# One-core transformer megakernel: delta products of the scan one chunk earlier, row factors and bias rows made one stage earlier

**Profile.** The page is one execution under the profiler, slowest core; times in us unless marked ns, Lnnn a source line. Parts: engine busy times, 40 slices in busy tenths (PEclk is TensorE's granted clock), DMA queues, the critical chain, the costliest instruction groups (busy, mean ns, idle before and its releaser), DMA issues. The chain is left out here.

```text
span 1493.2 us, 42827 instructions
## 1 busy us (share of the span) xinstructions
PE 1253.8 (84%) x18024; PEld 941.2 (63%) x18024; DVE 976.2 (65%) x2162; ACT 753.7 (50%) x1455; POOL 490.8 (33%) x463
## 2 busy tenths in 40 slices
PE   2999767766795899779975899999999997799998
PEld 2888622222574677667745677777787776666665
DVE  1999678998797699757734454545455554266666
ACT  1676567774595687556663343444344342222222
POOL 2556435674113356434410222332322422000000
PEclk9999968889799699979987898999899998599999
DMA  7000000000000000000020000000000000000001
GB/s 230 17 16 16 2 11 0 1 0 1 0 1 1 26 19 17 2 2 2 2 57 1 2 3 4 4 3 4 3 3 3 4 3 3 12 17 16 23 17 39
DMA packets 21502, 21.95 MB, mean 15 GB/s; under 512 B 2960, under 2 KB 20032, under 8 KB 20928
## 3 DMA queue, kind: packets, MB, share of 16 engines
q1 hardware_dynamic: 19872, 18.65, 4.3%
q10 hardware_dynamic: 1440, 0.57, 0.1%
HBM read 16.53 MB, written 2.10 MB: 12 GB/s over the span
## 5 line engine op out<-in xcount | busy, mean ns | idle before, releaser
L1915 DVE TENSOR_TENSOR m_masked<-m_lower,all_pack_cst 128x1024 f32<-128x1024 f32 x64 | 78.1, 1220 | 99.6 <-PE m_lower L1702 99.6
L2081 PE MATMUL s_up<-s_xT,s_expert_weights 128*128 128x512 f32 x272 | 130.0, 601 | 0.0
L1829 POOL TENSOR_TENSOR m_q_factors<-all_pack_cst,m_c 128x512 f32<-128x512 f32 x16 | 16.8, 1049 | 312.3 <-DVE m_c L1892 312.3
L973 PE MATMUL b_y_bank<-b_states_c,all_pack_cst 128*128 128x512 f32 x128 | 79.4, 722 | 42.3 <-DVE b_states_c L927 40.9
L2054 ACT ACTIVATE s_gates<-s_up,s_expert_weights 128x512 f32<-128x512 f32 x68 | 46.7, 687 | 131.3 <-PE s_up L2081 131.3
L1794 ACT ACTIVATE m_inverse_T<-m_change 128x512 f32<-128x512 f32 x64 | 38.2, 597 | 121.7 <-PE m_change L1690 121.7
L733 POOL TENSOR_TENSOR b_inverse_u<-b_inverse,b_sqrt_delta_x 128x512 f32<-128x512 f32 x64 | 79.6, 1273 | 49.8 <-ACT b_inverse L802 49.3
L2108 PEld LDWEIGHTS s_down<-s_down_weights,s_gated 128*128 128x128 f32 x544 | 71.2, 191 | 33.1 <-issue 31.1
L2161 DVE SCALAR_TENSOR_TENSOR s_gated<-s_up,s_expert_weights,s_gates 128x512 f32<-128x512 f32 x68 | 51.0, 750 | 61.8 <-ACT s_gates L2054 61.7
L1639 PE MATMUL m_front<-m_hT,all_pack_w_e 128*128 128x128 f32 x512 | 88.9, 323 | 2.4 <-DVE m_q_products L1903 1.2
L1702 PE MATMUL m_lower<-m_inverse,m_k_products 32*128 32x64 f32 x2048 | 73.8, 279 | 10.8 <-ACT m_outT L1801 5.7
(11 more groups left out here) (434 smaller groups left out, 3324.2 us busy)
## 6 DMA issues: line engine op xcount, KB each, us to landing
s_expert_weights<-in_experts_dram SPq DMA_DIRECT2D x17, 193.5 KB, 2.4
all_pack_w_e<-in_w_e_dram SPq DMA_DIRECT2D x1, 2056.0 KB, 17.6
a_context<-in_ctxT_dram SPq DMA_DIRECT2D x16, 128.0 KB, 2.2
dc_context<-in_ctxT_dram SPq DMA_DIRECT2D x16, 128.0 KB, 2.2
all_pack_w_d<-in_w_d_dram SPq DMA_DIRECT2D x1, 1408.0 KB, 14.0
all_pack_w_c<-in_w_c_dram SPq DMA_DIRECT2D x1, 1026.0 KB, 10.1
turned_rows<-all_x_tiles SPq DMA_DIRECT2D x4, 256.0 KB, 3.0
all_residual_tiles<-turned_rows SPq DMA_DIRECT2D x4, 256.0 KB, 4.7
```

Of the source, the lines that this page charges most:

```text
L973: pe.matmul(yp[:, s // NSTATE % 2, :], k.c["ident"], hc[:, s % 4, :], start=False, stop=s % NSTATE == NSTATE - 1).then_inc(added, 1)
L1915: dve.tensor_tensor(Ym[:, :, :, :], Yp[:, :, 0:256].rearrange("p q (g n) -> p q g n", n=64), k.c[f"lvl{l}"].unsqueeze(1).unsqueeze(1).to_b ...
L2081: mm = pe.matmul(up[:, c % 2, h, :], w[p % 2]["fc1"][:, h * F1:(h + 1) * F1], xT[:, chunk(c)], start=True, stop=True)
```

**Starting point.**

| what | us |
|---|---|
| time, median of 3 runs (lowest to highest) | 1492.69 (1483.35 to 1495.61) |
| profiled execution, its own time | 1495.0 |
| its span in the trace | 1493.2 |
| granted TensorE clock, mean of the span | 0.919 |
| TensorE matmul / VectorE / ScalarE / GpSimd busy | 1253.8 / 976.2 / 753.7 / 490.8 |
| first instruction of experts, dc, ds, feed-forward | 373.02 / 485.16 / 635.20 / 757.28 |
| last of the three clearing memsets of dc, of ds ends | 487.15 / 637.19 |
| first turns of experts' input on TensorE, fourth ends | 376.61, 383.66 |
| bias row of dc, of ds on TensorE, second half | 487.62 to 490.41 / 637.66 to 639.23 |
| scan, 200 to 308 us: VectorE waits for GpSimd's `b_inverse_u` | 16.9 in 7 waits, longest 4.0 |

**Computes.**

```python
x = x + L0_xattn(layernorm(x), ctx, mask)   # conv attention, 16 heads, 256 keys a tile
x = x + L0_attn(layernorm(x))               # selective scan: delta = clamp(softplus(xn @ W_delta + b)); 16 states
x = x + L0_ffn(layernorm(x))                # 4 experts, the best two weighted, layer norm at the end
x = x + L1_xattn(layernorm(x), ctx, mask)   # cross attention, self attention, feed-forward, each with a layer norm
x = x + L1_attn(layernorm(x))               # fast-weight memory, 16 heads
x = x + L1_ffn(layernorm(x))                # 15 routed experts and shared ones
# attention: softmax(q k^T + mask) v @ wo + bo; the bias row bv @ wo + bo is the same for every row
# layernorm: (x - mean) * rstd, rstd = 1 / sqrt(var + eps): the "row factors" are rstd and -mean * rstd
```

**Patch.** In the scan, `rate(1)` is issued in front of the states, and `rate(c + 2)` at state 9 of chunk c. The bias rows of dc and ds are made at the start of the experts' stage, on TensorE and ScalarE, and kept in `k.bias_rows`. The row factors of dc are made at the end of the experts' stage, those of ds at the end of dc, those of the feed-forward at the end of ds: aggregation on VectorE by groups of four tiles, `Ln` and `Exp(-0.5 x)` on ScalarE, kept in `k.x_rstd` and `k.x_nm`. The attention stages dc and ds load no function table of their own, and the feed-forward loads only the one for Gelu. The waits for the cleared tiles move behind the first turned tile.

```diff
 def attention(..., own_keys, given=None):          # given: None for a, 0 for dc, 1 for ds
-        bias_rows = sb("bias_rows", [P, P])
+        bias_rows = sb("bias_rows", [P, P]) if given is None else k.bias_rows[:, given, :]
-        rstd = sb("rstd", [P, NT])
-        nm = sb("neg_mean", [P, NT])
+        rstd, nm = k.x_rstd, k.x_nm
 ...
+            if given is None:      # ScalarE: table, Sqrt, bias copies; VectorE: aggregate, reciprocal, nm; TensorE: bias row
 ...
             def x(i, j):           # ScalarE
+                if i == 0:
+                    act.wait_ge(zeroed, 3)
 ...
             def attended(i, j):    # ScalarE
                 act.activation(aT[:, :, :, :], turned_p, ACT.Copy).then_inc(aT_ready, 1)
+                if given is not None and i and i % 4 == 0:
+                    next_root(i // 4 - 1)
+
+            def next_root(c):
+                r = slice(4 * c, 4 * c + 4)
+                act.wait_ge(next_varied, c + 1)
+                act.activation(std[:, r], variances(k)[:, r], ACT.Ln, bias=k.eps[:, :]).then_inc(next_logs, 1)
+                act.wait_ge(next_logs, c + 1)
+                act.activation(k.x_rstd[:, r], std[:, r], ACT.Exp, scale=-0.5).then_inc(next_roots, 1)
+            if given is not None:
+                next_root(3)       # behind the last tile
 ...
             def add_out(i, j):     # VectorE
-                dve.bn_stats(k.st[:, bass.ds(6 * i, 6)], into[:, tile(i)])
+                ins = dve.bn_stats(k.st[:, bass.ds(6 * i, 6)], into[:, tile(i)])
+                if given is not None and i % 4 == 3:
+                    ins.then_inc(next_six, 1)
+                    dve.wait_ge(next_six, i // 4 + 1)
+                    for t in range(i - 3, i + 1):
+                        ins = dve.bn_aggr(k.mv[:, 2 * t:2 * t + 2], k.st[:, 6 * t:6 * t + 6])
+                    ins.then_inc(next_varied, 1)
+            if given is not None:
+                dve.wait_ge(next_roots, 4)
+                dve.scalar_tensor_tensor(k.x_nm[:, :], mean, -1.0, k.x_rstd[:, :], ALU.mult, ALU.mult)
 ...
             def value(i, j):       # TensorE
+                if i == 0:
+                    pe.wait_ge(zeroed, 3)
 def scan_stage(nc, k):             # TensorE
             skip(0)
+            rate(1)
             pe.wait_ge(first_moved, 16 * 3)
 ...
-                if n == 1 and c < NC - 1:
-                    rate(c + 1)
+                if n == 9 and c < NC - 2:
+                    rate(c + 2)
 def experts_stage(nc, k):
                 def end_stats(c):  # VectorE
                         ins = dve.bn_stats(k.st[:, 6 * t:6 * t + 6], k.xs[:, column(t)])
+                    order(ins)
+                    for t in range(4 * c, 4 * c + 4):
+                        ins = dve.bn_aggr(k.mv[:, 2 * t:2 * t + 2], k.st[:, 6 * t:6 * t + 6])
+                    ins.then_inc(next_varied, 1)
                 end_stats(3)
+                dve.wait_ge(next_roots, 4)
+                dve.scalar_tensor_tensor(k.x_nm[:, :], mean, -1.0, k.x_rstd[:, :], ALU.mult, ALU.mult)
 ...
+                for n in range(2):                         # ScalarE, ahead of the second Ln
+                    act.wait_ge(attended, n + 1)
+                    act.activation(bias_T[:, n, :, :], hp[:, n, 0, 0:2 * P]..., ACT.Copy).then_inc(attended_copied, 1)
                 for c in range(4):
                     act.activation(hT[:, c * 512:(c + 1) * 512], zp[:, c % 2, :], ACT.Copy).then_inc(hT_ready, 1)
+                    if c == 1:
+                        for n in range(2):
+                            act.wait_ge(biased, n + 1)
+                            act.activation(k.bias_rows[:, n, :], hp[:, n, 1, 0:P], ACT.Copy).then_inc(bias_copied, 1)
 ...
+                    if i == 14:
+                        next_root(0)                       # as in attention
                 end_root(2)
+                next_root(1)
+                next_root(2)
                 end_root(3)
+                next_root(3)
 ...
+                for n, (bv_row, _, _) in enumerate(late):  # TensorE: 8 matmuls for dc, 8 for ds
+                    ...
+                    mm.then_inc(attended, 1)
+                def bias_row(n):                           # 5 matmuls: ones x bo, then four of bias_T x wo
+                    ...
                 for c in range(4):
+                    if c == 2:
+                        bias_row(0)
+                        bias_row(1)
                     pe.wait_ge(h_ready, c + 1)             # four turns of chunk c follow
                 def hidden(i):
+                    pe.wait_ge(bias_copied, min(i + 1, 2))
 def feed_forward(nc, k):
-                aggregate(dve, Order(dve, stats, 1), k)
-                dve.wait_ge(std_made, 1)
-                dve.reciprocal(rstd[:, :], std[:, :]).then_inc(made, 1)
-                dve.wait_ge(made, 1)
-                act.preload_act_table_set("sqrt_and_others")
-                act.wait_ge(stats, 1)
-                act.activation(std[:, :], variances(k), ACT.Sqrt, bias=k.eps[:, :]).then_inc(std_made, 1)
```

More of the change, by code:

```diff
@@ L283, in _, with attention @@
             order.end()
-def attention(nc, k, st, wq, wk, wv, wo, bq, bk, bv_row, bo_row, src, affine, mask_terms, own_keys):
+def attention(nc, k, st, wq, wk, wv, wo, bq, bk, bv_row, bo_row, src, affine, mask_terms, own_keys, given=None):
     taps = len(wq)
@@ L315, in attention @@
         aT = sb("attendedT", [P, 2, 2, P])
-        bias_rows = sb("bias_rows", [P, P])
+        bias_rows = sb("bias_rows", [P, P]) if given is None else k.bias_rows[:, given, :]
         std = sb("std", [P, NT])
-        rstd = sb("rstd", [P, NT])
-        nm = sb("neg_mean", [P, NT])
+        rstd, nm = k.x_rstd, k.x_nm
+        mean = k.mv[:, :].rearrange("p (t two) -> p t two", two=2)[:, :, 0]
         sc = ctx.enter_context(nc.psum_tensor(f"{st}_scores", [P, 4, 512], F32))
@@ L342, in attention @@
         zeroed, stats, std_made, rstd_made = sem("zeroed"), sem("stats"), sem("std_made"), sem("rstd_made")
+        next_six, next_varied, next_logs, next_roots = sem("next_six"), sem("next_varied"), sem("next_logs"), sem("next_roots")
         bias_steps, bias_copied = sem("bias_steps"), sem("bias_copied")
@@ L401, in _ @@
         def _(act):
-            act.preload_act_table_set("sqrt_and_others")
-            act.wait_ge(stats, 1)
-            act.activation(std[:, :], variances(k), ACT.Sqrt, bias=k.eps[:, :]).then_inc(std_made, 1)
[L405 to L409, removed]
+            if given is None:
+                act.preload_act_table_set("sqrt_and_others")
+                act.wait_ge(stats, 1)
+                act.activation(std[:, :], variances(k), ACT.Sqrt, bias=k.eps[:, :]).then_inc(std_made, 1)
+                act.wait_ge(zeroed, 3)
+                act.wait_ge(bias_steps, 1)
+                act.activation(aT[:, :, 0, :], turned_p[:, :, 0, :], ACT.Copy).then_inc(bias_copied, 1)
+                act.wait_ge(bias_steps, 2)
+                act.activation(bias_rows[:, :], out_p, ACT.Copy).then_inc(bias_copied, 1)
             def norm_in(i, j):
@@ L460, in attended @@
                 act.activation(aT[:, :, :, :], turned_p, ACT.Copy).then_inc(aT_ready, 1)
-            act.preload_act_table_set("exp_and_others")
-            act.wait_ge(rstd_made, 2)
+                if given is not None and i and i % 4 == 0:
[6 more added lines that the diff above has]
+                act.activation(k.x_rstd[:, r], std[:, r], ACT.Exp, scale=-0.5).then_inc(next_roots, 1)
+            if given is None:
+                act.preload_act_table_set("exp_and_others")
+                act.wait_ge(rstd_made, 2)
             unrolled(act, {"n": norm_in, "x": x, "q": q, "k": key, "E0": exp(0), "E1": exp(1), "T0": turn(0), "T1": turn(1), "O": attended}, ACT_PERIOD)
+            if given is not None:
+                next_root(3)
         @block.vector
         def _(dve):
-            order = Order(dve, stats, 1)
-            aggregate(dve, order, k)
-            dve.wait_ge(std_made, 1)
[L471 to L474, removed]
+            if given is None:
+                order = Order(dve, stats, 1)
+                aggregate(dve, order, k)
+                dve.wait_ge(std_made, 1)
+                dve.reciprocal(rstd[:, :], std[:, :]).then_inc(rstd_made, 1)
+                dve.wait_ge(rstd_made, 1)
+                dve.scalar_tensor_tensor(nm[:, :], mean, -1.0, rstd[:, :], ALU.mult, ALU.mult).then_inc(rstd_made, 1)
             def highest(b):
@@ L500, in add_out @@
                 dve.wait_ge(out_done, i + 1)
-                dve.wait_ge(biased, i + 1) if first else dve.wait_ge(bias_copied, 2)
+                if first:
+                    dve.wait_ge(biased, i + 1)
                 into = k.xs if first else k.rs
@@ L514, in _ @@
                 pe.wait_ge(k.late_loaded, 16 * 5)
[L517 to L531, removed]
+            if given is None:
+                bv = k.rows[:, ROWS.index(bv_row) * P:ROWS.index(bv_row) * P + P + 16]
```

(71 more changed lines are left out.)

**Outcome.** Faster: a run takes 0.67% less time than it did.

The changed kernel takes 1479.39 us (median of 22 runs, 1469.87 to 1490.93) against 1486.84 us (22 runs, 1480.77 to 1500.22) for the kernel before. The measured ratio is 0.9933 with a 95% interval of 0.9913 to 0.9953, so 10.0 us less (7.0 to 12.9 of 1486.84); the two medians by themselves lie 7.5 us apart, which is inside that interval. The forecast was 1482, within 1472 to 1491, about 11 us less than the 1492.69 of the first three runs.

The account below looks back on a forecast made before the run. Barriers put each stage's front and tail on the path; VectorE paces the scan, waiting for GpSimd, which waits for ScalarE. 7 + 11.2 - 7.1, about 11 us gained (0.7%), gives 1482 us, range 1472 to 1491.

Parts of the forecast that it names:

- Scan: In the scan, ScalarE's three waits for the delta product, 8.1 us together, were to shrink; 7 us gained.
- the third wait: In the scan, ScalarE's 1.14 us wait for the delta product, which may be covered, so 7 us was counted.
- Fronts: At the starts of dc, ds and feed-forward, work can begin 4.4, 4.8 and 2.0 us earlier; 11.2 gained together.
- Tails: At the ends of experts, dc and ds, a root's chain with negated mean and hand-off takes about 1.2 us; 3.6 given back.
- Bias rows: Between the turns of experts' input: 5.6 us at low clock, 3.1 at high, TensorE gaps about 2; 1.5 given back.
- Loops: Inside the stages' loops, aggregations and roots cost some 2 us, given back.
- The way to slower: ScalarE stalls 2 us per root in dc/ds (12 in six), bias rows cost 4, scan's pause moves to its roots; 1501.

**Why the prediction was right, and where its terms were not.**

The main cause of the gain is that the scan's delta product is issued earlier. With that one move alone, and all else as before, the kernel measured 0.9961 of the time of before (0.9931 to 0.9990) and its scan fell from 188.6 to 178.5 us; with everything changed but that move it measured 0.9994 (0.9963 to 1.0025). The whole change measured 0.9933 (0.9913 to 0.9953), 10.0 us less, where about 11 were forecast. By the stages of the traces nearly all of it is the scan's; by the times alone the rest of the change could have given some us too, as 0.9961 and 0.9933 have intervals that overlap.

- **Scan: forecast 7 us, read 9.8.** The mechanism was as forecast. ScalarE works in order, so its waits of 3.90, 3.04 and 1.14 us for the delta product held back the factors behind them, GpSimd's products and so VectorE. They are gone, and VectorE waits 8.6 us for GpSimd instead of 17.6. When ScalarE was made to wait again for 6.9 us in all, with TensorE's order as changed, the scan grew by 6.6. The size was off because the third wait was counted as covered by slack and wasn't: VectorE's pause behind it fell from 2.69 to 1.75 us, 0.9 of the 1.14. In addition VectorE's pause behind a root fell from 1.65 to 0.56 us, and a wait of 0.77 for a row of C, which had stood behind the product on TensorE, went. A table switch still stands on either side of each softplus: from 209.17 to 210.47 in the changed kernel, 1.30 us from the load to the next function. The Trainium skill, page "ScalarE: Activation LUTs", section "What ACT_TABLE_LOAD costs", gives 2.66 us for a switch, of which 1.28 is the load and the rest a drain; the trace agrees with the load (1.28) and shows no drain in the next activation's start.
- **Fronts: forecast 11.2 us, read 11.2.** dc 4.4, ds 4.8, feed-forward 2.0, each as forecast: what was left in front was GpSimd's clearing in ds and the context's DMA in dc. Both had been read from the trace of before.
- **Tails: forecast 3.6 us, read 3.7.** Aggregate, Ln, Exp, negated mean, one after the other at a barrier, 1.2 in each of three stages. Ln and Exp cost no table load: ScalarE's rows from the experts' start (363.66) to the feed-forward's (748.91) hold one load at either end and none between. The Trainium skill, page "ScalarE: Activation LUTs", section "Table sets: the hidden batching unit", lists ln and exp in one set; the trace agrees.
- **Bias rows: forecast 1.5 us, read 2.8.** This is the term most under-sized. The forecast took TensorE's work of 5.6 us at the low clock or 3.1 at the high one, set it against gaps of 2 us, and counted a value between the two. The clock granted was the low one up to the end of the turns (0.51 over 13.4 us, though TensorE was busy for 10.9 of them), as it had been before the change (0.50 over the 10.2 us of the same stretch), so only the low-clock price applied: 5.6 less 2 makes 3.6, and the turns ended 3.2 us later. With the bias rows left out the experts took 114.5 us instead of 117.3. The clock's later fall, behind the small router products, can't be put down to them: it fell there in the kernel before as well (0.99 over 6.7 us, then 0.52 over 3.2).
- **Loops: forecast 2 us for the aggregations and roots inside the stages, not well separated.** What the fronts, tails and bias rows leave over is about 1.8 us in dc, 0.8 in ds and 1.2 in the experts, 3.8 together; but dc took 146.8 to 148.7 us in four traces that have the same dc, so this term is not known to better than 2 us.

So the forecast held as a sum in which two errors met: the scan gave 2.8 more than counted, and of the 11.2 us won at the fronts only 0.7 to 2.6 was left over the four stages, where 4.1 were counted. That the gain came within 1 us of the forecast is luck in that measure. So is the nearness of the time itself, as the forecast started from 1492.69 us, about 6 above the median of all 22 runs. The way to slower had ScalarE held up for 2 us at each root inside dc and ds, and that didn't come: in dc's and in ds's list of waits ScalarE stands still for an aggregation once, 2.3 us, at the last root, behind the last tile. Nor did the scan's pause move to its roots, as VectorE's pause behind a root fell. Its 4 us for the bias rows lay as far above the 2.8 read as the 1.5 counted lay below.

**What to carry to other kernels.**

An engine that works in order and feeds two others passes each wait on: look for its waits on a product that could have been issued long before, and move the product's issue to a gap of its issuer; here that cost nothing that the scan's length shows. Work moved across a barrier is only cheaper where it meets idle time on the other side: row factors behind the last tile are as serial as they were in front of the first, and matmuls put among a chain of turns lengthen the chain. Read stages one by one: here an untouched stage differed by 9 us between two traces, as much as the whole effect.

**What was not expected of the hardware.**

- TensorE busy for 10.9 of 13.4 us had the low clock granted throughout (0.51). More work on TensorE in front of a stage didn't bring it the high clock in time.
- Busy without a pause, TensorE still went from the high clock back to the low one behind 32 products of 4 columns: from 0.98 over 6.7 us to 0.51 over 6.6 in the changed kernel, and from 0.99 over 6.7 us to 0.52 over 3.2 in the kernel before.
- The memory stage, with the same code, took 472.3 us in one trace and 463 to 467 in five others. In the one its granted clock was 0.92 and TensorE was busy for 423.4 us, in the others 0.93 to 0.94 and 413.1 to 416.7.
